# Cross-attention and a routed expert layer: another order of loads, score products, router steps and dispatch

## What was changed

The first half of W_kv (the keys') is queued ahead of the first half of x; POOL makes its constants ahead of the first rstd, and DVE normalizes tile 0 first and tiles 1 to 3 later. The score products of tiles 2 and 3 are issued around the last value outputs, which get other PSUM banks. `logits(0)`, `count_ranks(0)` and `tokens_x2T(1)` go inside or ahead of other products. One-hots are made by one `tensor_scalar` per pair, with `q_of` in float32. `first_one_hots` no longer stands behind the wait for the row list. The residual sums of tiles 6 and 7 go from DVE to an ACT copy and a POOL addition, and `other_experts`, which gives the experts of slots 5 to 22, goes from DVE to POOL. At the end the four identity products that brought x2 into PSUM are gone; DVE adds x2 as it reads PSUM.

```diff
-        q_of = sb("q_of", [P, T, K], F16)
+        q_of = sb("q_of", [P, T, K])
-        OWN = {("vT", 1): 3, ("vT", 2): 4, ("voT", 4): 0, ("voT", 5): 1}
+        OWN = {("vT", 1): 3, ("vT", 2): 4}
@@ SyncE @@
+            sp.dma_start(wkv_sb[:, 0:INNER], w_kv[:, 0:INNER]).then_inc(ld["wk"], 16)
             sp.dma_start(x_sb[:, 0:TB, :], x_v[:, 0, :, :]).then_inc(ld["x0"], 16)
-            sp.dma_start(wkv_sb[:, 0:INNER], w_kv[:, 0:INNER]).then_inc(ld["wk"], 16)
@@ GpSimd @@
+            other_constants()
             rstd_step(0)
-            other_constants()
...
+            def add_last(t):
+                pool.wait_ge(y_copied, t - FIRST + 1)
+                pool.wait_ge(x2_ok, t)
+                pool.tensor_tensor(x2[:, t, :], x_sb[:, t, :], y_out[:, t, :], ALU.add).then_inc(x2_ok, 1)
+            def other_experts():
+                pool.wait_ge(base_ok, 1)
+                pool.tensor_tensor(end_e[:, :], base[0:1, :], padded[0:1, :], ALU.add).then_inc(eid_p, 1)
...
+                for k in range(3):
+                    some = E >> (k + 1)
+                    pool.tensor_tensor(ended[:, 0:some, :], ended[:, 0:some, :], ended[:, some:2 * some, :], ALU.add).then_inc(eid_p, 1)
+                    pool.wait_ge(eid_p, 5 + k)
+                pool.tensor_scalar(eid[:, FULL:NT], ended[:, 0, :], float(E - 1), None, ALU.min).then_inc(eid_ok, 1)
             shift_logits(range(0, FIRST), G - 1, shift_ok)
+            for t in groups[2]:
+                add_last(t)
...
                 if j == FULL:
                     last_powers()
+                    other_experts()
                 gather(j)
@@ ScalarE @@
                 if i == 1:
                     exps(0)
+            exps(1)
...
                 if i == EARLY_VO - 1:
-                    exps(1)
                     act.wait_ge(st_mm, slot[("xnT", 2)] + 1)
...
+            empty_x2T(0)
             empty_pT(TB + 1)
-            empty_x2T(0)
...
-            empty_pT(TB + 2)
-            empty_x2T(1)
+            empty_pT(TB + 2, 1, lambda: empty_x2T(1))
...
             act.preload_act_table(ACT.Silu)
+            for t in groups[2]:
+                act.wait_ge(*((y_own, t - T + 4) if t in Y_OWN else (st_mm, slot[("y", t)] + 1)))
+                act.activation(y_out[:, t, :], y_bank(t), ACT.Copy).then_inc(y_copied, 1)
...
-            act.wait_ge(own_mm, 2)
-            act.activation(xn[:, TB:T, :], OWN_AT[1].rearrange("p (t d) -> p t d", d=P), ACT.Copy).then_inc(o_ok_2, 1)
@@ VectorE @@
-            ln_apply(0, x_sb, xn)
+            ln_apply(0, x_sb, xn, xn_tiles[0])
             for n, (kind, i) in enumerate(plan):
                 if kind == "g":
+                    if i == 0:
+                        ln_apply(0, x_sb, xn, xn_tiles[1])
                     copy_bank(n, kind, i)
...
-                ins = dve.tensor_tensor(perm[:, pairs, :], iota_q[:, :]..., q_of[:, g.start:g.stop, :]..., ALU.is_equal)
+                for t in groups[n]:
+                    for k in range(K):
+                        ins = dve.tensor_scalar(perm[:, t * K + k, :], iota_q[:, :], q_of[:, t, k:k + 1], None, ALU.is_equal)
...
             ranks(0)
             blocks_of(0)
-            one_hots(0, range(0, TB // 2))
+            add_direct(5)
+            one_hots(0)
             shifts(1)
             top_two(1)
-            one_hots(0, range(TB // 2, TB))
...
             first_tiles()
+            first_one_hots()
+            load_expert(0)
             dve.wait_ge(idx_1_mm, 1)
             dve.tensor_scalar(idx[:, 0:FULL], FIRST_AT, row_base[:, 0:1], None, ALU.add).then_inc(idx_1_ok, 1)
-            first_one_hots()
-            add_direct(6)
-            add_direct(7)
+            late_stats(6)
+            late_stats(7)
             taken_blocks()
-            load_expert(0)
...
             gated(0)
-            other_bases()
-            other_experts()
             load_expert(1)
             load_expert(2)
+            other_bases()
             ranks(2)
             blocks_of(2)
+            other_tiles()
+            one_hots(2)
+            gated(1)
             dve.wait_ge(ld["bias"], 16)
             bias_down(0)
-            gated(1)
-            other_tiles()
-            one_hots(2)
             other_rows()
             gated(2)
...
+            dve.wait_ge(own_mm, 2)
+            dve.tensor_tensor(xn[:, TB:T, :], x2[:, TB:T, :], OWN_AT[1].rearrange("p (t d) -> p t d", d=P), ALU.add).then_inc(o_ok_2, 1)
@@ TensorE @@
             value_out(2)
+            score_mm(2)
             value_out(4)
-            score_mm(2)
+            score_mm(3)
...
                 if i == EARLY_VO - 1:
-                    for t in range(3, LEAD):
-                        score_mm(t)
...
-            attend(TB, open_y(TB), range(CH))
+            bank = open_y(TB)
+            attend(TB, bank, range(CH // 2))
             logits(0)
-            attend(TB + 1, open_y(TB + 1), range(CH))
+            attend(TB, bank, range(CH // 2, CH))
+            bank = open_y(TB + 1)
+            attend(TB + 1, bank, range(CH // 2 + 1))
+            count_ranks(0)
+            attend(TB + 1, bank, range(CH // 2 + 1, CH))
+            prob_T(TB + 2, 0)
+            tokens_x2T(1)
+            for i in range(1, len(pt_groups)):
+                prob_T(TB + 2, i)
+            logits(1)
             for i in range(len(pt_groups)):
-                prob_T(TB + 2, i)
-            count_ranks(0)
-            tokens_x2T(1)
-            for i in range(len(pt_groups) - 1):
                 prob_T(TB + 3, i)
-            logits(1)
-            prob_T(TB + 3, len(pt_groups) - 1)
...
-            count_ranks(2)
-            up(1)
+            up(1, lambda: count_ranks(2))
...
             expert_xT(4)
+            slot_rows(T * K, tile_hit, OTHER_AT, hit_ok, idx_mm)
             down(1)
             up(3)
             load_expert(4)
-            slot_rows(T * K, tile_hit, OTHER_AT, hit_ok, idx_mm)
...
-            for t in range(TB, T):
-                pe.matmul(own_at(t), ident[:, :], x2[:, t, :], start=(t == TB), stop=False, skip_group_check=True)
```

More of the change, by code:

```diff
@@ L181, in build @@
         out_row = sb("out_row", [P, NT], U32)
-        ended = sb("ended", [1, NT - FULL, E])
+        ended = sb("ended", [1, E, NT - FULL])
         end_e = sb("end_e", [1, E])
@@ L256, in build @@
         perm_ok = sem("perm_ok")
+        y_copied = sem("y_copied")
+        base_ok = sem("base_ok")
+        eid_p = sem("eid_p")
         hit_ok = sem("hit_ok")
@@ L571, in last_powers @@
                                    shifted[:, FIRST:T, :].rearrange("p t e -> p (t e)"), ALU.pow).then_inc(expo_2_ok, 1)
+            def add_last(t):
[5 more added lines that the diff above has]
+                pool.tensor_tensor(end_e[:, :], base[0:1, :], padded[0:1, :], ALU.add).then_inc(eid_p, 1)
+                pool.wait_ge(eid_p, 1)
+                pool.tensor_tensor(end_e[:, :], end_e[:, :], taken_e[0:1, :], ALU.add).then_inc(eid_p, 1)
+                pool.wait_ge(eid_p, 2)
+                pool.tensor_tensor(ended[:, :, :], iota_j[0:1, FULL:NT].rearrange("p (o j) -> p o j", o=1).broadcast_to([1, E, NT - FULL]),
+                                   end_e[:, :].rearrange("p (e o) -> p e o", o=1).broadcast_to([1, E, NT - FULL]),
+                                   ALU.subtract).then_inc(eid_p, 1)
+                pool.wait_ge(eid_p, 3)
+                pool.tensor_scalar(ended[:, :, :], ended[:, :, :], 0.0, None, ALU.is_ge).then_inc(eid_p, 1)
+                pool.wait_ge(eid_p, 4)
+                for k in range(3):
[3 more added lines that the diff above has]
+                pool.tensor_scalar(eid[:, FULL:NT], ended[:, 0, :], float(E - 1), None, ALU.min).then_inc(eid_ok, 1)
             shift_logits(range(0, FIRST), G - 1, shift_ok)
+            for t in groups[2]:
+                add_last(t)
             def gather(j):
@@ L698, in _, with empty_pT @@
                 if i == EARLY_VO - 1:
-                    exps(1)
                     act.wait_ge(st_mm, slot[("xnT", 2)] + 1)
                     empty_xnT(2, stage_bank(("xnT", 2))).then_inc(st_free, 1)
-            def empty_pT(t):
+            def empty_pT(t, ahead_of=None, first=None):
                 for i, g in enumerate(pt_groups):
+                    if i == ahead_of:
+                        first()
                     act.wait_ge(st_mm, slot[("pT", t, i)] + 1)
@@ L812, in ln_stats, with ln_apply @@
                     dve.bn_aggr(mv[:, t, :], stats[:, t, :]).then_inc(ln_mv, 1)
-            def ln_apply(n, src, dst):
+            def ln_apply(n, src, dst, tiles):
                 dve.wait_ge(ln_pool, 2 * n + 2)
-                for t in norms[n]:
+                for t in tiles:
                     dve.tensor_scalar(dst[:, t, :], src[:, t, :], mv[:, t, 0:1], rstd[:, t:t + 1],
@@ L928, in blocks_of, with one_hots @@
                                        ALU.subtract))
[L930 to L939, removed]
+            def one_hots(n):
```

(33 more changed lines are left out.)

## What the kernel has to compute

```python
x = x + xattn(layernorm(x), ctx, W_q, W_kv, W_out, ln_gamma, ln_beta)
x = x + ffn(layernorm(x), Wg, bg, W1, b1, W3, b3, W2, b2)
# x: (2, 512, 128), ctx: (2, 77, 128), all float32
# xattn: 16 heads of 64; another layernorm, softmax(q k^T / 8) v, times W_out
# ffn: softmax(x @ Wg + bg) over 8 experts, the two best, gates divided by their sum + 1e-6;
#      out += gate * ((silu(x @ W1[e] + b1[e]) * (x @ W3[e] + b3[e])) @ W2[e] + b2[e]), inner width 512
```

## Baseline

| what | value |
|---|---|
| time, median of 3 executions | 155.66 us (154.34 to 155.89) |
| time of the profiled execution | 154.62 us |
| its span in the profile | 152.9 us |
| PE busy | 141.0 us (92%) |
| DVE busy | 101.7 us (66%) |
| POOL busy | 86.2 us (56%) |
| ACT busy | 77.3 us (51%) |
| mean granted TensorE clock | 0.997 of 2.4 GHz |
| chain that ended last | PE 76%, DVE 12%, ACT 5%, issue 2%, DMA 2% |

### Its profile

One profiled execution on the slowest core, in us unless ns is written; L12 is line 12 of the kernel. 1 busy time (PEld: TensorE's weight loads), 2 busy tenths in 40 slices (PEclk: granted clock), 3 DMA queues, 4 the chain that ended last, 5 costly groups with the idle time before them and its releaser, 6 DMA issues.

```text
span 152.9 us, 4062 instructions
## 1 busy us (share of the span) xinstructions
PE 141.0 (92%) x1208; PEld 134.0 (88%) x1208; DVE 101.7 (66%) x313; ACT 77.3 (51%) x209; POOL 86.2 (56%) x106
## 2 busy tenths in 40 slices
PE   5998978889999999987988989999999999999991
PEld 5997857779998999986887889999999999999991
DVE  0529789969999996888686877347454364485441
ACT  3178483787464594940255223453675644634131
POOL 3542934395845787211785077777777777776000
PEclk9999999999999999999999999999999999999998
DMA  4999996140000002127967518987779776811343
GB/s 132 333 325 290 271 151 97 31 134 8 0 0 6 2 0 95 47 69 201 291 201 234 182 34 202 336 265 221 209 151 365 256 265 194 273 57 56 101 190 137
DMA packets 20013, 24.50 MB, mean 160 GB/s; under 512 B 3085, under 2 KB 11625, under 8 KB 19993
## 3 DMA queue, kind: packets, MB, share of 16 engines
q1 hardware_dynamic: 17952, 20.57, 47.3%
q0 software_dynamic: 1440, 2.82, 5.9%
q10 hardware_dynamic: 601, 0.87, 1.6%
HBM read 19.91 MB, written 4.33 MB: 159 GB/s over the span
## 4 chain that ended last, share of the span: by engine, by line
PE 76%; DVE 12%; ACT 5%; issue 2%; DMA 2%; DVEq 1%
PE psum L1407 23%; PE psum L1420 13%; PE psum L1469 9%; PE psum L1451 6%; PE psum L1176 3%; PE psum L1178 3%; PE psum L1177 3%; PE psum L1434 2%; DMA ctx_sb<-in_ctx_dram 2%; PE psum L1193 2%; ACT g_room L655 2%; PE psum L1210 1%; PE psum L1246 1%; DVE perm L935 1%; PE psum L1392 1%
## 5 line engine op out<-in xcount | busy, mean ns | idle before, releaser
L1407 PE MATMUL psum<-probT,w 128*128 128x128 f32 x368 | 45.2, 276 | 0.3 <-ACT probT L741 0.3
L1407 PEld LDWEIGHTS psum<-probT,w 128*128 128x128 f32 x368 | 43.0, 192 | 0.5 <-ACT probT L741 0.5
L752 ACT ACTIVATE prob<-psum,bias_col 128x128 f32<-128x128 f32 x92 | 26.3, 368 | 33.4 <-PE psum L1407 32.3
L1110 DVE SCALAR_TENSOR_TENSOR probT<-psum,bias_col,prob 128x128 f32<-128x128 f32 x92 | 26.1, 345 | 23.2 <-ACT prob L752 22.8
L585 POOL DMA_INDIRECT g_room<-xf_scratch,idx x22 | 22.1, 1003 | 17.6 <-DVE idx L1040 5.9
L1420 PE MATMUL psum<-w,probT 128*128 x184 | 24.6, 277 | 1.6 <-DVE probT L1110 1.6
L547 POOL TENSOR_TENSOR prob<-prob,rowsum 128x1232 f32<-128x1232 f32 x8 | 18.0, 2250 | 11.7 <-DVE rowsum L848 11.7
L1420 PEld LDWEIGHTS psum<-w,probT 128*128 128x128 f32 x184 | 22.4, 191 | 2.0 <-issue 2.0
L594 POOL DMA_INDIRECT y_scratch<-xnT,out_row x16 | 16.3, 1018 | 5.5 <-issue 4.0
L1469 PE MATMUL psum<-vo,probT 128*128 128x128 f32 (+1 forms) x160 | 19.3, 276 | 0.0
L1469 PEld LDWEIGHTS psum<-vo,probT 128*128 128x128 f32 (+1 forms) x160 | 18.5, 192 | 0.0
(11 more groups left out here) (181 smaller groups left out, 202.3 us busy)
## 6 DMA issues: line engine op xcount, KB each, us to landing
w<-in_L_ffn_W_dram SPq DMA_DIRECT2D x54, 256.0 KB, 5.4
early<-in_L_xattn_W_kv_dram SPq DMA_DIRECT2D x2, 512.0 KB, 5.9
y_scratch<-zero_rows SPq DMA_DIRECT2D x2, 512.0 KB, 8.7
x_sb<-in_x_dram SPq DMA_DIRECT2D x2, 256.0 KB, 4.8
early<-in_L_xattn_W_q_dram SPq DMA_DIRECT2D x1, 512.0 KB, 5.9
early<-in_L_xattn_W_out_dram SPq DMA_DIRECT2D x1, 512.0 KB, 8.3
early<-in_L_ffn_b_dram SPq DMA_DIRECT2D x1, 512.0 KB, 3.8
xf_scratch<-xf SPq DMA_DIRECT2D x2, 256.0 KB, 2.2
```

The costliest lines, as they stand in the source:

```text
L752: act.activation(silu[:, j % 2, c, :], psum[:, 2 * (j % 2), c * P:(c + 1) * P], ACT.Silu, bias=bias_col[:, 0, bass.ds(expert, 1), c]).then ...
L1110: dve.scalar_tensor_tensor(out=hT[:, j % 2, c, :], in0=psum[:, 2 * (j % 2) + 1, c * P:(c + 1) * P], scalar=bias_col[:, 1, bass.ds(expert[j ...
L1407: ins = pe.matmul(psum[:, 2 * (j % 2) + a, c * P:(c + 1) * P], w13[:, j % WR, a, c * P:(c + 1) * P], xt[:, j % XR, :], start=True, stop=True)
```

## A guess before measuring

TensorE runs expert slots without a gap from 88.5 us to the end, so gains come only from starting that stretch 2.6 us earlier and 0.8 us at the tail: 3.4 us, to 152.3 us, between 150.6 and 154.5 us.

## Measured

Run time went up by 1.9%.

The changed kernel takes 158.9 us (median of 4 executions, 156.91 to 159.78) beside 155.77 us before: a ratio of 1.0188, 95% interval 1.014 to 1.0235. It is 1.9% slower, where 152.3 us had been forecast. Its executions come in two kinds: one of 156.91 us with a mean granted TensorE clock of 1.0, and three of 158.82 to 159.78 us with 0.988 or 0.989, of which the ratio leaves the slowest out as disturbed. The profiled one is of the second kind: 158.82 us, span 156.7 us.

What follows compares the result with a forecast made beforehand.

Steps and rivals of the forecast that it cites:

- the start: Stage up to the key products: no gain, since the weights were there in time and a later x had slack.
- the router: Expert selection stage: DVE no longer waits for the logits, so it starts 1.3 us earlier, and the rank count comes sooner.
- The one-hots are off the chain: Router: the one-hots would no longer stand on the chain where they were; no size of its own was given.
- Slot 0's product: First expert slot: its product starts at 70.8 us instead of 72.55, its one-hots no longer behind the row list; 1.8 us.
- The dispatch: Slots behind slot 0: dispatch numbers on GpSimd and the row list ahead remove some 1.0 us of waiting.
- the two DVE waits of 0.75 and 0.88 us: Waits in the slots behind slot 0, of which some 1.0 us was to be removed.
- The tail: End of the kernel: identity products go, 0.9 us, less about 0.1 us for the DVE sum; net 0.8 us.
- The attention stage: Attention: TensorE reaches its steady loop up to 2 us sooner, but DVE, almost without gaps, hardly moves.
- the 1.3 us wait: Attention: TensorE's wait of 1.3 us at the third score product would go.
- The slower way: Experts' numbers late on GpSimd: TensorE waits 4 to 5 us before slot 5, 157.5 us; slower by over 1%: chance 0.07.

## Afterwards

### Why the prediction was wrong

The forecast was a gain of 3.4 us, to 152.3 us; the measured time was 158.9 us, 1.9% over the kernel before.

**The main cause is the start, which the prediction set at nothing.** The keys' weights, now queued ahead of the first half of x, made the context land 1.5 us later, and the start came 3.1 us late. The prediction said that TensorE reached the key products straight out of its warm-up products, so that another order of the keys' weights and x could not matter. It looked at the two transfers that change places and not at the third that shares the DMA engines: the context, 77 KB, issued from ACT's queue at the same time. With 512 KB of keys' weights in place of 256 KB of x beside it, the context came at 5.6 us and not at 4.1 us. Everything on TensorE begins with it: the warm-up products behind it then took 3.6 us in place of 2.3, the key products 2.6 in place of 2.3. Whether the slower warm-up products come from the late context is not shown: with the context in time they took anything from 2.2 to 3.6 us. What is late at the start stays late: from the transposes of the queries' weights, which end it, to the router's first logits it took 49.99 us in the kernel before with either order of the transfers, and 47.97 us in the changed kernel with either. This order alone, on the kernel before, gave a ratio of 1.0184, with a mean clock of 1.0 in every execution; undone in the changed kernel it took the ratio from 1.0188 to 1.0033. With the selection made by a reduction (the next cause) in both kernels, issuing the context ahead, with the keys still ahead of x, took the ratio from 1.0102 to 0.9936. The Trainium skill, "DMA: Bandwidth & Descriptors", section "Queues, rings and completion order", says that the queues of SyncE and ScalarE are rings on the same 16 DMA engines, served in turn. The traces agree: the context's landing moved by 1.5 us with its own issue at 0.8 us unmoved.

**The second cause is in the router, where the prediction had only gains.** It was right that the logits would come ahead and DVE not wait for them: with x first and the selection mended the first logits were 1.4 us earlier than before. But that moved the selection, an addition of two SBUF operands on DVE, into GpSimd's product of the last probabilities, and it took 2.14 us in place of 0.20. Made by a reduction, with one operand, it took 0.22 us at the same place, and the kernel gained 0.9% (1.0188 to 1.0102 with the keys first, 1.0033 to 0.9939 with x first). With x first, 1.3 us of it stay when only executions at full clock are compared (155.30 to 154.02 us on average); with the keys first nothing can be told apart there (156.91 us in one execution, 156.11 to 156.92 in five), and what gain there is may be that fewer executions had their clock fall (1 of 6 in place of 3 of 4). The Trainium skill, "SBUF — State Buffer", section "Who interferes with whom", states the rule: "A DVE instruction with two SBUF inputs contends with a GpSimd instruction that reads SBUF", and a `tensor_reduce` does not. The traces agree: 2.14 us against 0.22 us beside the same product of 2.24 us. In the kernel before the same addition started at 60.66 us, 0.1 us after GpSimd's product had ended; that slack was luck, and the prediction never looked for what would now stand beside what. With the reduction in place a later operation on DVE, the rounding of the ranks (`floor_i`, a `tensor_scalar` with one tensor operand), stood in turn: 0.88 us in place of 0.17, to the end of the same product.

**The selection also stopped TensorE in the middle of its products.** The changed kernel puts the rank count between two halves of tile 5's attention products; TensorE stood there 1.8 us, and then ran at 1.2 GHz for about 3.4 us (1.3 us of the stretch from 64 to 66 us, all from 66 to 68 us, a little behind). That it happens in some executions only fits the times: 156.9 us at a mean clock of 1.0 and 158.8 to 159.8 us at 0.988 or 0.989. So some 2 us of the median of 158.9 us are the clock's, in three of four executions; the prediction had no term for it. With the count put behind the products, and x first, nothing was gained (1.0055 beside 1.0033, with overlapping intervals), since DVE stood as long and TensorE then waited 0.9 us for the selection and 1.0 us for DVE's next sum.

**"The one-hots are off the chain" was wrong.** The prediction counted on the one-hots to be off the chain where they were; in the change their two halves are made in one piece. The eight one-hots take 1.4 us, 0.17 us each, no less than the two broad operations of 0.69 us did, and all of it now stood ahead of the second group's logits on DVE, where one half had stood before. In the changed kernel with x first and the selection by a reduction, the ranks came 2.2 us sooner than before and the second logits not at all sooner (63.99 us; 64.00 before). From the first logits to the second DVE took 5.35 us before and 6.73 us here: 0.7 us more are the second half of the one-hots, and 0.7 us the `floor_i` that stood beside the GpSimd product. With the halves split again, and tile 5's sum ahead of the ranks, the ratio went from 0.9936 to 0.9884. The sum moved alone changed nothing, so the split counts, on its own or with the sum.

**Slot 0's product was mis-sized: 1.8 us forecast, 0.5 us found.** The product was to start at 70.8 us in place of 72.55. In the changed kernel it started at 77.59 us; with x first and the selection mended at 72.65 us, in a profile whose start was 0.6 us later than that of the kernel before, so 0.5 us sooner when the start is counted out. From the row numbers' hits to that product it was 1.99 us before (70.56 to 72.55 us) and 1.51 us there (71.14 to 72.65). Warm-up products of about 1 us stand on TensorE between the row list and the product, and one-hots of 0.96 us on DVE; taking one wait out left the others. The head start that the 1.8 us also counted had been lost ahead of the second logits.

**The dispatch: 1.0 us forecast, 0.6 us found.** 1.0 us was expected of the two DVE waits of 0.75 and 0.88 us. With x first and the selection mended TensorE waits 0.78 and 0.24 us there, 0.6 us less. The old order of the dispatch, put back in the best kernel (selection by a reduction, context ahead, tile 5's sum ahead of the ranks, one-hots split), gave 0.9923 beside 0.9884, the same direction, not apart by the intervals. The prediction's own terms, 1.8 and 1.0 us, make 2.8 us and not the 2.6 it put into its sum.

**The tail was mis-sized: 0.8 us forecast.** Alone on the kernel before it gave 0.9982 (0.9955 to 1.001), 0.3 us by the medians. TensorE's work was shortened by 0.9 us, but the end waited for rows that come back from DRAM, and behind them for two DVE sums in series (0.69 and 0.68 us).

**The attention stage was under-sized.** The prediction argued that DVE has almost no gap there, so that its side hardly moves. The score products' order alone, on the kernel before, gained 0.5% (0.995), 0.8 us, and the first logits came 0.8 us sooner, counted from the end of the start. With the 1.3 us wait, which went as forecast, the first logits of the changed kernel came 2.0 us sooner, counted so, where the prediction had 1.3.

**The slower way that the prediction named did not happen.** The experts' numbers did come late on GpSimd, 90.7 us in place of 81.1 us, but no wait of TensorE stood behind them. The kernel was slower for reasons that it had not named. (By its own terms, 4 to 5 us on 152.3 us, that way comes to 156.3 to 157.3 us, not 157.5.)

The account in ratios: the transfer order +1.6% (1.0188 to 1.0033), the standing selection +0.9% (1.0033 to 0.9939), and the rest of the change -0.6%, or 0.9 us of the 3.4 us forecast. The whole, +1.9%. The falls of the clock are inside these ratios. Where no clock had fallen the order measured +1.8% on the kernel before and +1.6% with the selection mended (1.0102 to 0.9939); the selection then measured +0.8% with x first.

### What to carry to other kernels

When transfers are reordered, ask for every load in flight, on every queue, and above all the smallest that everything waits for, not only for the two that change places; issuing that one first made the order of the others harmless here. When a step is moved earlier, look at what runs beside it in its new place: an addition of 0.2 us became one of 2.1 us beside a GpSimd product, and a reduction at its place did not; but then an operation of one operand behind it stood 0.7 us beside the same product. Mending the first instruction that stands shows the next. A head start on one engine is worth only what the queue behind it lets through: find the next instruction on each engine that the step feeds, and put work that nobody waits for behind it.

### What the runs showed of the hardware

- The same 16 warm-up products took 2.21 to 3.62 us from profile to profile, 3.62 us in one where the context was there at 3.78 us, although the clock column says 1.00 there. At the start of the execution that column did not show the slower products; their own durations did. In all three profiles with the keys' weights first and the context behind them they took 3.62 us, and the key products 2.64 to 3.34 us, against 2.26 to 2.37 us in the other eleven.
- After a stretch in which TensorE was busy 2.19 of 4 us, its clock fell to 0.50 for about 3.4 us in one execution and not in another of the same kernel. The kernel before never had a mean clock under 0.996 in 102 executions beside these runs. The falls came behind different gaps: behind the standing selection at 62 us in the profiles where it was still an addition (3 of 4, 3 of 12 and 5 of 12 executions of three such kernels), and behind the row numbers at 83 to 87 us in the three profiles with a fall where it was a reduction. Kernels with the reduction and the new dispatch order had a mean clock under 0.99 in 5 of 54 executions (six kernels, the best one's 1 of 7 among them), the one with the old order in none of 12. That the gap of the new dispatch order makes them likelier was not settled by these counts.
- DVE operations in SBUF stood to the end of a GpSimd `tensor_tensor` of 2.24 us that had started before them: an addition of 32 columns (2.14 us, 0.20 alone) and a `tensor_scalar` of 8 int32 columns (0.88 us, 0.17 alone). A `tensor_reduce` of 64 columns beside the same product took 0.22 us.
- A DVE one-hot of 128 columns by `tensor_scalar`, float16 in and out, took 0.17 us each; four in one broad `tensor_tensor` took 0.69 us. Splitting them into single-operand forms bought nothing.
